# Contexts and value blocks first in the load order, gates as eight jobs of one bank, row-wise input norm, orders set anew

## What was changed

Contexts and the value blocks of layer 0 are issued ahead of x, its rows and the bias columns, which get a place of their own later (`cols`). At the end a gate is no longer a job of two banks: each of r, u and n has one job for each half m of its columns, in a bank of its own, with the state part (rows 0) and the input part (rows 2) as separate entries, and `gp` for the part of n that takes r times the state. The norm of the routed rows applies gain and offset along rows (`rc`, `rn`), from a row pair that is loaded (`rin`), and its transposes are split by ScalarE and VectorE as those of every other norm; `affine` is gone. `rt` is cut in `ri` and `rt`; `gr`, `gu` and `gn` of VectorE in `rp`, `um` and `ns`, one for each half. The norms of the routed rows have their own statistics columns. The gate weights are loaded at other places in the order, and the orders of all five engines are set anew, in the four layers too.

```diff
@@ PE_WORDS, its start and its end (the middle, four layers, is ordered anew) @@
-    "turn.0.1:0 turn.0.0:1 v.0.1.4:0 v.0.1.5:2 v.0.0.5:3 v.0.0.1:1 v.0.0.2:4 qk.0.0:5 qk.0.1:1 qk.0.2:3 qk.0.4:2 "
...
-    "y.3.2.1.4.8 s1.0:4 xt.1:2 tk.1.1:3 s1.1:2 t1.0:5 p1.0:3 t1.1:2 turn.12.1:4 turn.12.0:5 p1.1:2 it.0:3 gs.r.0:4 it.1:2 "
-    "gs.u.0:6 gs.r.2 gs.u.2 gn.2:4 gn.0 yt.1:4 yt.0:5")
+    "v.0.0.2:0 v.0.0.4:1 v.0.1.4:2 v.0.0.0:3 v.0.1.5:4 turn.0.0:5 v.0.0.5:0 turn.0.1:1 v.0.0.1:6 v.0.0.3:5 qk.0.0:1 "
...
+    "f.3.0:2 f.3.2:1 f.3.3:4 tT.0.0:1 y.3.2.0.0.4:7 y.3.2.0.4.8 y.3.2.1.0.4:4 xt.0:5 y.3.2.1.4.8 s1.0:5 xt.1:4 "
+    "turn.12.0:6 s1.1:4 t1.0:5 tk.1.1:7 p1.0:5 t1.1:4 turn.12.1:6 p1.1:7 gs.r.1.0:6 gs.u.1.0:4 gs.u.0.0:5 it.0:7 "
+    "it.1:1 gs.r.0.0:0 gs.r.0.2 gs.r.1.2 gs.n.0.2:7 gs.u.1.2 gs.u.0.2 gp.0.0 gs.n.1.2:6 gp.1.0 gp.1.1 gp.0.1 yt.1:6 "
+    "yt.0:7")
@@ DVE_WORDS, its start and its end @@
-    "stat.0.0 stat.0.1 cen.0.1 norm.0.1 ctx.1 turn.0.1 cen.0.0 norm.0.0 wl.0.ca_v.1 ctx.0 turn.0.0 wl.0.sa_q.0 "
...
-    "tk.1.0 s1.0 stat.12.1 tk.1.1 cen.12.1 norm.12.0 s1.1 norm.12.1 rt.0 turn.12.0 turn.12.1 rt.1 rn.0 rn.1 it.0 "
-    "it.1 gr gu gn yt.1 yt.0 out.1 out.0")
+    "ctx.0 wl.0.ca_v.0 ctx.1 stat.0.0 wl.0.ca_v.1 cen.0.0 stat.0.1 norm.0.0 cen.0.1 norm.0.1 wl.0.sa_q.0 turn.0.0 "
...
+    "turn.11.1 g.3.1 g.3.0 g.3.2 g.3.3 tT.0.0 tk.0.0 tT.1.1 res.12.0 tk.0.1 stat.12.0 cen.12.0 res.12.1 norm.12.0 "
+    "s1.0 stat.12.1 ri.0 s1.1 cen.12.1 turn.12.0 norm.12.1 tk.1.1 ri.1 rt.0 rc.0 turn.12.1 rt.1 rn.0 rc.1 rn.1 it.0 "
+    "it.1 wl.4.l1_n.0 rp.0 rp.1 um.1 um.0 ns.1 ns.0 yt.1 yt.0 out.1 out.0")
@@ POOL_WORDS, its end @@
-    "bias.10.0 wl.3.ff_1.1 pow.11.0 pow.11.1 bias.11.0 wl.3.ff_2.0 wl.3.ff_2.1 bias.11.1 pow.12.0 wl.4.l1_u.0 "
-    "pow.12.1 rt.0 rt.1 out.1 out.0")
+    "wl.3.ff_1.0 bias.10.1 wl.3.ff_2.1 wl.3.ff_2.0 bias.10.0 pow.11.0 bias.11.0 pow.11.1 wl.4.l1_u.0 bias.11.1 "
+    "pow.12.0 wl.4.l1_r.0 pow.12.1 rt.0 rt.1 out.1 out.0")
@@ SP_WORDS, its start and its end @@
-    "x w.0.ca_v.0 rows.0 ctx.1 w.0.ca_v.1 ctx.0 w.0.sa_q.0 w.0.sa_k.0 w.0.sa_k.1 w.0.sa_q.1 w.0.sa_v.0 w.0.sa_v.1 "
...
-    "w.3.sa_o.0 rows.10 w.3.sa_o.1 w.3.ca_q.0 w.3.ca_q.1 w.4.l1_p.0 w.4.l1_r.0 w.4.l1_n.0 w.3.ca_o.0 w.3.ca_o.1 "
-    "w.3.ff_1.0 w.3.ff_1.1 w.3.ff_2.0 w.3.ff_2.1 rows.12 rows.11 rows.13 w.4.l1_u.0 store.1 store.0")
+    "ctx.0 w.0.ca_v.0 ctx.1 w.0.ca_v.1 x rows.0 w.0.sa_q.0 w.0.sa_k.0 w.0.ca_k.0 w.0.sa_k.1 w.0.sa_q.1 cols "
...
+    "w.3.ff_2.0 w.3.ff_2.1 w.4.l1_p.0 rows.11 w.4.l1_u.0 rows.12 w.4.l1_r.0 rows.13 rin w.4.l1_n.0 store.1 store.0")
-WIDE = ("ss", "st", "s", "t", "gs", "gn")
+WIDE = ("ss", "st", "s", "t")
@@ -238,8 +239,10 @@
         return "ot", job[1], CA, job[2] // 4
     if job[0] == "sp":
         return "ot", job[1], SA, job[2]
-    if job[0] in ("gs", "gn"):
-        return job[:len(job) - 1]
+    if job[0] in ("gs", "ta"):
+        return ("gs",) + job[1:3]
+    if job[0] == "gp":
+        return "gs", "n", job[1]
     return job
 
...
@@ -471,6 +474,7 @@
                 kind = job[0]
                 if kind == "x":
                     sp.dma_start(X[:, :, :].rearrange("p b d -> p (b d)"), x).then_inc(x_in, 16)
+                elif kind == "cols":
                     sp.dma_start(cols[:, :], cols_in).then_inc(cols_loaded, 16)
                 elif kind == "ctx":
                     b = job[1]
@@ -487,6 +491,10 @@
                         sp.wait_ge(bias_added, max(POOL_NTH["bias", e - 2, b] for b in range(B)))
                     sp.dma_start(RW[:, e % 2, :, :].rearrange("p k d -> p (k d)"),
                                  rows_in[e:e + 1, :].broadcast_to([128, 3 * D])).then_inc(rows_loaded[e % 2], 16)
+                elif kind == "rin":
+                    sp.wait_ge(ready["p"], PE_NTH["p", L - 1, 2 * HP - 1])
+                    sp.dma_start(RI.rearrange("p k d -> p (k d)"),
+                                 rows_in[EVENTS + 1:EVENTS + 2, 0:2 * D].broadcast_to([T, 2 * D])).then_inc(in_rows, 16)
                 elif kind == "store":
                     b = job[1]
                     sp.wait_ge(y_done, DVE_NTH["out", b])
...
                     turn(o[:, T:T2], routed[:, b, 128:256], T).then_inc(ready[kind], 1)
                 elif kind == "gs":
 
-                    _, which, rows = job
+                    _, which, m, rows = job
                     await_block(pe, L, "l1_" + which)
                     for b in range(B):
                         if rows == 0:
                             low_ready(L * PHASES, b)
                         else:
                             await_freed(pe, ("it", b))
-                    for m in range(2):
-                        hs, ls = (hTh, hTl) if rows == 0 else (inTh, inTl)
-                        last = gate(ps[:, bank + m, 0:T2], "l1_" + which, m, hs, ls, rows, rows == 0, rows == 2)
-                        if rows == 2:
-                            last.then_inc(ready["g" + which], 1)
-                elif kind == "gn":
-
-                    rows = job[1]
-                    if rows == 2:
-                        await_block(pe, L, "l1_n")
-                        for b in range(B):
-                            await_freed(pe, ("it", b))
-                        for m in range(2):
-                            gate(ps[:, bank + m, 0:T2], "l1_n", m, inTh, inTl, 2, True, False)
-                    else:
-                        wh, wl = wblock("l1_n")
-                        for k in range(2):
-                            pe.wait_ge(rp_split, k + 1)
-                            for m in range(2):
-                                cc = slice(k * D + m * 128, k * D + m * 128 + 128)
-                                last = three(ps[:, bank + m, 0:T2], wh[:, cc], wl[:, cc], rph[:, k, :], rpl[:, k, :],
-                                             False, k == 1)
-                                if k == 1:
-                                    last.then_inc(ready[kind], 1)
+                    hs, ls = (hTh, hTl) if rows == 0 else (inTh, inTl)
+                    gate(o[:, 0:T2], "l1_" + which, m, hs, ls, rows, job in BANK, rows == 2 and which != "n") \
+                        .then_inc(ready[kind], 1)
+                elif kind == "gp":
+
+                    _, m, k = job
+                    pe.wait_ge(rp_split, DVE_NTH["rp", k])
+                    wh, wl = wblock("l1_n")
+                    cc = slice(k * D + m * 128, k * D + m * 128 + 128)
+                    three(o[:, 0:T2], wh[:, cc], wl[:, cc], rph[:, k, :], rpl[:, k, :], False, k == 1) \
+                        .then_inc(ready[kind], 1)
...
-                            .then_inc(freed[bank] if m else cand_done, 1)
+                elif kind == "it":
+                    b = job[1]
+                    act.wait_ge(ready[kind], PE_NTH[job])
+                    copy(inTh[:, :, b * T:(b + 1) * T], o[:, 0:T2].rearrange("p (k t) -> p k t", k=2)).then_inc(in_high, 1)
+                elif kind == "ta":
+
+                    _, which, m = job
+                    if which == "n":
+                        act.wait_ge(ready["gp"], PE_NTH["gp", m, 1])
+                        nc.scalar.activation(cT[:, m, :], o[:, 0:T2], ACT.Tanh,
+                                             bias=cols[:, L1_V + 6 + m:L1_V + 7 + m]).then_inc(freeing(job), 1)
+                    else:
+                        dst, c0 = (rT, 2) if which == "r" else (uT, 0)
+                        act.wait_ge(ready["gs"], PE_NTH["gs", which, m, 2])
+                        nc.scalar.activation(dst[:, m, :], o[:, 0:T2], ACT.Tanh, bias=hcols[:, c0 + m:c0 + m + 1],
+                                             scale=0.5).then_inc(freeing(job), 1)
...
-            def affine(job, full, high, low, b, g0, b0):
-
-                dve.wait_ge(ready[job[0]], PE_NTH[job])
-                tt = slice(b * T, (b + 1) * T)
-                for k in range(2):
-                    last = nc.vector.tensor_scalar(full[:, k, tt], ps[:, bank_of(job), k * T:(k + 1) * T],
-                                                   cols[:, g0 + k:g0 + k + 1], cols[:, b0 + k:b0 + k + 1], ALU.mult, ALU.add)
-                step(last)
-                step(nc.vector.tensor_copy(high[:, :, tt], full[:, :, tt]))
-                nc.vector.tensor_tensor(low[:, :, tt], full[:, :, tt], high[:, :, tt].bitcast(F32), ALU.subtract) \
-                    .then_inc(freeing(job), 1)
...
                 elif kind == "it":
-                    affine(job, inT, inTh, inTl, job[1], L1_V, L1_V + 2)
+                    b = job[1]
+                    tt = slice(b * T, (b + 1) * T)
+                    dve.wait_ge(in_high, ACT_NTH[job])
+                    nc.vector.tensor_tensor(inTl[:, :, tt], o[:, 0:T2].rearrange("p (k t) -> p k t", k=2),
+                                            inTh[:, :, tt].bitcast(F32), ALU.subtract).then_inc(freeing(job), 1)
...
+                elif kind == "ri":
+
+                    b = job[1]
+                    await_freed(dve, ("s1", b))
```

(163 more changed lines are left out.)

## What the kernel has to compute

```python
for i in range(4):                       # x: (16, 112, 256), 16 heads of 64
    h = ln(x, ln1_g[i], ln1_b[i]);  q, k, v = split(h @ w_qkv[i])
    x = mha(q, k, v) @ w_sa_o[i] + b_sa_o[i] + x
    h = ln(x, ln2_g[i], ln2_b[i]);  k, v = split(context @ w_kv[i])   # context: (16, 375, 192)
    x = mha(h @ w_q[i], k, v) @ w_ca_o[i] + b_ca_o[i] + x
    h = ln(x, ln3_g[i], ln3_b[i])
    x = gelu(h @ w_ff1[i] + b_ff1[i]) @ w_ff2[i] + b_ff2[i] + x
tok = context @ W_proj + b_proj
routed = softmax(x @ tok.T / sqrt(256)) @ tok
ps_n, in_n = ln(x, g_state, beta_state), ln(routed, g_input, beta_input)
u = sigmoid(concat(ps_n, in_n) @ W_u + b_u)
r = sigmoid(concat(ps_n, in_n) @ W_r + b_r)
cand = tanh(concat(r * ps_n, in_n) @ W_n + b_n)
return ln((1 - u) * x + u * cand, g_out, beta_out)
```

## The kernel as it stood

| | before |
|---|---|
| time, median of 3 | 551.93 us (551.79 to 551.98) |
| the profiled execution, its own time | 551.43 us |
| its span, slowest core (3) | 549.7 us |
| spans of the 8 cores | 542.3 to 549.7 us |
| TensorE matmul busy | 508.9 us (93%), 4260 instructions |
| VectorE, ScalarE, GpSimd busy | 397.7, 336.4, 144.4 us |
| granted TensorE clock, by core | 0.984 to 0.993 |

### One profiled run, no edit

One profiled execution on the slowest core, in us unless ns is written; L12 is line 12 of the kernel. 1 busy time (PEld: TensorE's weight loads), 2 busy tenths in 40 slices (PEclk: granted clock), 3 DMA queues, 4 the chain that ended last, 5 costly groups with the idle time before them and its releaser, 6 DMA issues.

```text
span 549.7 us, 12531 instructions; the slowest of 8 cores (542.3 to 549.7 us)
## 1 busy us (share of the span) xinstructions
PE 508.9 (93%) x4260; PEld 439.4 (80%) x4260; DVE 397.7 (72%) x791; ACT 336.4 (61%) x880; POOL 144.4 (26%) x201
## 2 busy tenths in 40 slices
PE   0499999999999989999999999999999999999974
PEld 0398978788998878889988887789987878889863
DVE  1568868786758769885767788886558678894755
ACT  2439678874557738775639658784358467774401
POOL 2103030134032332323314216224532230235110
PEclk9999999999999989999999999999999999999968
DMA  6622553231343232411342233221332121240200
GB/s 182 227 78 78 148 176 112 86 106 72 91 144 110 79 115 78 136 49 39 124 166 77 77 107 98 97 78 69 99 123 79 39 78 40 78 135 2 68 0 17
DMA packets 14989, 51.59 MB, mean 94 GB/s; under 512 B 1792, under 2 KB 2016, under 8 KB 14928
## 3 DMA queue, kind: packets, MB, share of 16 engines
q1 hardware_dynamic: 14928, 50.80, 29.0%
HBM read 50.57 MB, written 0.23 MB: 92 GB/s over the span
## 4 chain that ended last, share of the span: by engine, by line
PE 74%; DVE 9%; ACT 5%; issue 5%; DMA 4%; POOL 1%; SPq 0%; DVEq 0%; POOLq 0%; ACTq 0%
PE ps L559 9%; PE ps L545 8%; PE ps L726 8%; PE ps L547 7%; PE ps L546 7%; PE ps L750 7%; PE ps L586 6%; PE ps L592 5%; PE ps L587 5%; ACT probs L854 3%; DMA values<-ctx_t 2%; PE ps L574 2%; PE ps L573 2%; DMA stage<-weights 2%; PE ps L672 2%
## 5 line engine op out<-in xcount | busy, mean ns | idle before, releaser
L521 POOL TENSOR_TENSOR w_low<-stage,w_high 128x256 fp32r<-128x256 f32 x136 | 104.1, 796 | 256.9 <-ACT w_high L845 249.6
L854 ACT ACTIVATE probs<-ps,minus_max 112x112 f32<-112x112 f32 (+1 forms) x258 | 116.5, 500 | 36.3 <-DVE minus_max L1080 29.5
L845 ACT ACTIVATE w_high<-stage 128x1024 fp32r<-128x1024 f32 x78 | 82.7, 1072 | 26.0 <-DMA stage<-weights 12.7
L1080 DVE TENSOR_REDUCE minus_max<-ps 112x2 f32<-112x750 f32 x64 | 58.3, 933 | 13.3 <-PE ps L726 12.5
L586 PE MATMUL ps<-hT_high,w_high 128*128 128x224 f32 x256 | 65.4, 280 | 2.6 <-ACT values L845 1.4
L559 PEld LDWEIGHTS ps<-ident,probs 112*125 112x125 f32 (+1 forms) x518 | 59.5, 175 | 10.1 <-issue 8.2
L559 PE MATMUL ps<-ident,probs 112*125 112x112 f32 (+1 forms) x518 | 64.6, 271 | 1.9 <-DVE probs L1091 0.8
L587 PE MATMUL ps<-hT_high,w_low 128*128 128x224 f32 x256 | 64.6, 277 | 0.0
L854 ACT ACTIVATION_READ_ACCUMULATOR probs<-ps,minus_max 112x1 f32 x258 | 61.6, 242 | 0.0
L1018 DVE TENSOR_TENSOR w_low<-stage,w_high 128x1024 fp32r<-128x1024 f32 x44 | 54.8, 1252 | 7.2 <-ACT w_high L845 7.0
L545 PE MATMUL ps<-w_high,g_high 128*112 128x256 f32 x192 | 55.2, 288 | 0.1
(11 more groups left out here) (137 smaller groups left out, 1082.7 us busy)
## 6 DMA issues: line engine op xcount, KB each, us to landing
stage<-weights SPq DMA_DIRECT2D x78, 512.0 KB, 3.6
event_rows<-rows SPq DMA_DIRECT2D x14, 384.0 KB, 4.7
probs<-weights SPq DMA_DIRECT2D x4, 512.0 KB, 10.8
values<-ctx_t SPq DMA_DIRECT2D x2, 376.0 KB, 10.9
values<-weights SPq DMA_DIRECT2D x1, 512.0 KB, 11.3
kT<-weights SPq DMA_DIRECT2D x1, 512.0 KB, 11.9
X<-x SPq DMA_DIRECT2D x1, 224.0 KB, 2.9
out<-values SPq DMA_DIRECT2D x2, 112.0 KB, 1.9
```

What stands on the lines that cost most here:

```text
L521: last = nc.gpsimd.tensor_tensor(WL[:, slot_of(n), cc], stages[stage_of(n)][:, cc], WH[:, slot_of(n), cc].bitcast(F32), ALU.subtract)
L845: return nc.scalar.activation(o, i, ACT.Copy)
L854: last = nc.scalar.activation(p, s, ACT.Exp, bias=least, scale=scale, accum_out=total)
```

## Timing with the edit

The kernel now needs 3.0% less time.

The changed kernel takes 0.9698 of the time before, 95% interval 0.9668 to 0.9727: about 16.7 us off 551.9 us. Its median of five executions is 548.79 us (535.27 to 552.04), because in three of them the cores of one die or of both ran at a granted clock of 0.94, which befalls executions of the kernel before too; the ratio compares the other two (535.27 and 535.71 us) with such undisturbed executions of the kernel before.

What follows compares the result with a forecast made beforehand. The prediction took TensorE to bound the kernel, with gains only from idle time at the two ends: 551.9 - 9 (start) - 4.5 (end), middle 0, gives 538.4 us; it forecast 538.5 us, range 532.5 to 545.5 us.

Steps and rivals of the forecast that it cites:

- The first job at 11.5 to 12.5 us: Start: with contexts and value blocks issued first, TensorE's first value job comes then instead of at 21.98 us; 9 us gained.
- The end, 4.5 us: From 515 us on: norm 12.0 ahead of the score maximum, gate jobs moved ahead and the row-wise norm gain 4.5 us together.
- the three state parts of gates: End: 18 matmuls at 0.21 us, moved ahead of the routed input's turns into TensorE's wait, make about 3.5 us.
- The row-wise norm's share: End: takes VectorE's 0.69 and 0.28 us off each transposed half, for a ScalarE copy; counted within the 4.5 us.
- The middle, 0 give or take 3 us: Between the ends: same work ordered anew, with 7 us of idle to gain or add to; no net change, give or take 3.
- The other side: Four layers: new orders put ScalarE's and VectorE's evictions in TensorE's way, 4 us or more each, about 555 us; slower: chance 0.04.

Runs made afterwards that it cites:

- the mended end: Kernel before with the changed kernel's jobs from the last feed-forward norm on, plus three joints mended (first token job, u-weight casts, added row pair load): ratio 0.9944, 548.8 us.

## Review

### Why the prediction came true, and what was mis-sized

The main cause of the measured gain stands at the start. TensorE's first useful job, a product of context and value weights, began at 20.6 us before and begins at 10.0 us now (mean of the cores; 21.98 and 10.83 us on the slowest), and of the 11.7 us of idle time that TensorE lost in the whole kernel (39.8 to 28.1 us, mean of the cores) 9.2 lie ahead of the norm after the first self-attention. The changed start and first layers alone, with all that follows as before, took 8.7 us off (ratio 0.9842, 0.9794 to 0.9890).

- The first job at 11.5 to 12.5 us, 9 us gained. Right in mechanism and in size: 9.2 us of idle time. The job starts at 10.83 us: the value block landed at 8.2 us, and ScalarE's table load (1.28 us), which the sum had put on the path, ran at 1.88 us while loads were under way. The first job came 10.6 us earlier and the next norm only 8.5, but this is no loss: before, two transposes (1.2 us) stood inside the old wait, and by that norm TensorE has now done 1.0 us more of its matmuls (49.8 against 48.8 us, mean of the cores).
- It took the loads and the engines' orders together. With only the load order changed the kernel took 4.9 us more (ratio 1.0088, 1.0058 to 1.0118): x lands at 12.15 us, and the engines' lists begin with its norm. The engines' orders with the old loads were not run; in the trace of before the first of the two contexts is there at 12.77 us, and with a cast (0.92 us) and two splits (0.55 us each) no such product could have begun before about 14.8 us, an estimate from these rows. The prediction counted the loads' landing and took the engines' orders for granted; the diff had both. The Trainium skill, "DMA: Bandwidth & Descriptors", section "Queues, rings and completion order", says that each DMA engine takes a queue's descriptors in the order of the ring. The traces agree: the context load takes 5.5 us from issue to landing when it is issued first and third and 10.9 us when fifth and seventh (the bias columns go out behind x, so the late context was seventh and not sixth), and x 8.7 us in place of 2.9.
- The end, 4.5 us. Measured 5.0 us from the norm ahead of layer 3's cross-attention to the last instruction, mean of the cores: some 3 us less idle time, and 2.1 us less for the matmuls themselves. With the new end alone, its gate weights where they were, the kernel took 3.1 us less (ratio 0.9944, 0.9918 to 0.9970). The named part of it is the three state parts of gates that run before the turned input: with these put behind, the changed kernel took 5.0 us more (540.07 and 540.87 against 535.27 and 535.71 us). This is the term that was mis-sized. The prediction gave them 3.5 us (18 matmuls at 0.21 us are 3.8) and 4.5 with the rest, if part of the slow clock stayed. It did not stay: with these matmuls ahead, the gates run at clock 1.00 and 0.11 us a matmul; with them behind, TensorE idled 2.32 us, the clock behind that wait was 0.66, and 16 matmuls came 0.21 us apart. The Trainium skill, "TensorE: Matmul & The Clock Gate", Part 1, says that the gate which follows how busy the engine has been knows two states, half rate and full rate; the matmuls' 0.21 and 0.11 us behind and without a wait agree with it.
- The row-wise norm's share of the end was not run by itself, nor was the form of eight jobs apart from their order. Both stay open.
- The middle, 0 give or take 3 us. Right: from the norm after the first self-attention to the norm ahead of layer 3's cross-attention TensorE idles 6.0 us before and 6.5 after (mean of the cores). The second norm comes 10.3 us earlier and the first 8.5, but no wait was won in these 1.8 us (2.0 as the mean of all eight cores): 1.0 us is work already done ahead of the first norm, 1.5 us is matmul time, which over the whole way to the second norm is that much shorter for the same work (411.3 and 409.8 us), and 0.5 us more idle time goes off again. The 1.5 us lie within what unchanged stretches drift by, and were not followed up. But the middle is no free ground. With the changed start alone TensorE idles 8.0 us there instead of 6.0, most likely since the fillers around the first of these norms had been used up, and the kernel gained 6.0 us in all (ratio 0.9891, 0.9854 to 0.9929); and the new start and new end around the old layers gave only 5.4 us (0.9902, 0.9874 to 0.9930), where the whole change gives 16.7. A part of this shortfall is a fault of a joint seen in the trace (3.14 us of VectorE idle for a token job in the wrong place). How the other microseconds divide between joints and the new order of the layers was not settled: the start with the first layers (8.7 us) and the mended end (3.1 us) make 11.8 of the 16.7 us.
- The other side, 4 us or more lost in each of the four layers, did not come. The points show 1.4 us lost in layer 2's self-attention and 3.7 us gained in its cross-attention, but the lists say that most of both is moved work: ahead of layer 2's self-attention TensorE now has two key jobs fewer, and ahead of its feed-forward part three value jobs fewer and one key job more. Its idle time is 0.5 us in the first of these stretches before and after, and 0.7 and 0.2 us in the second.

Together: 9 + 4.5 + 0 = 13.5 us predicted, and 16.7 us measured. By the mean of the cores the gain is 15.3 us: 9.2 of idle time at the start, 0.5 lost in the middle, 5.1 at the end (idle time and pace), and 1.5 of shorter matmul time ahead of the end that no term had. The remaining 1.4 us lie between the mean and the slowest core, which sets the time: the cores' spans lie 5.7 us apart now, 7.4 before. The forecast of 538.5 us against some 535.5 us lies inside its range.

### What to carry to other kernels

In a kernel that one engine bounds, look for that engine's idle time at the two ends first, and ask which job of it needs the least data: load that, and put it at the head of every engine's list, since an early load alone can make matters worse. Jobs used early are fillers taken from a later wait, so an engine order is tuned as a whole; a part of it put into the old order shows less than it is worth, and its trace must be read before its time is believed. Short independent matmuls ahead of a wait can pay twice, by filling it and by keeping the clock up behind it: here, at a wait of 2.3 us, 1.7 us of idle time and 1.6 us of pace. And an earlier norm is not yet a gain: count the jobs that the new list puts on its other side, or compare the idle time of the engine that bounds the kernel.

### What the runs showed of the hardware

- The same 376 KB load took 5.5 or 10.9 us from issue to landing by its place among the first issues, and x (224 KB) 2.9 or 8.7 us; in the first 10 us the core drew 195 GB/s with the contexts first and 139 GB/s before.
- With the three gate jobs behind a wait, TensorE ran 1.90 of 5 us, and the next 3.4 us of matmuls came at 0.21 us each, not 0.11. The move cost 5.0 us, and the moved work is 2.0 us at full clock.
- In both kernels TensorE's first value jobs went at half pace: matmuls of 512 columns started 0.43 us apart for the first 4.4 us in the kernel before and the first 5.7 us in the changed one, and 0.23 us apart behind that, though the granted clock of those stretches reads 1.00.
